# One select for four heads of a diagonal tile, and the second batch's reciprocals spread behind other requests

## The diff under test

On a diagonal tile GpSimd waits for all four heads' exponentials and runs one select over the four heads, except in step 0 of a quad, where the tile lies in two buffers and two selects remain. The semaphore rises by two at once.

In the last stage, the store of the second batch's reciprocals stays in chunk 1; the wait for it and the sixteen spreads move to chunk 3, behind the requests for the numerators of chunks 5, 6 and 7.

```diff
-            def spread(b):
-
+            def put_reciprocals(b):
                 sp.wait_ge(lrec_done, b + 1)
                 sp.dma_start(r_rows[bass.ds(b * H, H), :].rearrange("r (a w) -> (r a) w", w=H * CW // P), lr[:]).then_inc(r_out, 16)
+
+            def spread(b):
+
                 sp.wait_ge(r_out, (b + 1) * 16)
                 sp.wait_ge(mul_done, START + b * KT)
                 for k in range(KT):
...
                 else:
+                    put_reciprocals(0)
                     spread(0)
...
             def chunk(n, b, c):
                 if n == 1:
-                    spread(1)
+                    put_reciprocals(1)
                 if n + NX < NCHUNK:
 
                     sp.wait_ge(al_done, START + (n + 1) * KT)
                     load_numerators(1, c)
+                if n == NX - 1:
+
+                    spread(1)
...
                     c, j = STEPS[s]
                     o = (j - CT * c) * P
-                    for p in range(NPAIR):
-                        pool.wait_ge(exp_done, START + exps + s * HQ + 2 * p + 2).then_inc(pool_waited, 1)
-                        tile = (Pb[s % RING][:, 2 * p:2 * p + 2] if s else acc[0][p])[:, :, o:o + P]
+                    tiles = [Pb[s % RING][:, :, o:o + P]] if s else [acc[0][p][:, :, o:o + P] for p in range(NPAIR)]
+                    heads = HQ // len(tiles)
+                    for p, tile in enumerate(tiles):
+                        pool.wait_ge(exp_done, START + exps + s * HQ + heads * (p + 1)).then_inc(pool_waited, 1)
                         g.affine_select(out=tile, in_=tile, compare_op=ALU.is_ge, fill=0.0, base=0,
-                                        pattern=[[0, 2], [1, P]], channel_multiplier=-1).then_inc(sel_done, 1)
+                                        pattern=[[0, heads], [1, P]], channel_multiplier=-1).then_inc(sel_done, NPAIR // len(tiles))
```

## What the kernel has to compute

```python
x = L0_attn_x                                  # [2, 2048, 512] float32
xn = _layernorm(x)
q, k, v = ((xn @ W).reshape(B, T, 16, 32) for W in (Wq, Wk, Wv))
scores = einsum('bthd,bshd->bhts', q, k) * tril(ones((T, T)))   # zeroed, not -inf
attn = softmax(scores / T ** 0.5)
s = einsum('bhts,bshd->bthd', attn, v).reshape(B, T, 512) @ Wo
g = silu(layernorm(xn, gamma, beta) @ ternary(weight).T + bias)
out = x + s * g
```

## The kernel as it stood

| | |
|---|---|
| median of three executions | 1515.99 us (1511.0 to 1517.45) |
| the profiled execution's own time | 1510.48 us |
| its span | 1508.8 us, granted clock 0.995 |
| TensorE busy | 1474.0 us, 98% |
| VectorE, ScalarE, GpSimd busy | 69%, 51%, 61% |
| last stage | from 1412 us to the end |
| transfers in the last stage | 28.72 MB, mean 297 GB/s |

### Profiler output for the unedited kernel

How to read it: one execution, slowest core, us unless ns; L and a number is a source line. 1 busy time by engine, 2 the same in 40 slices (tenths; PEclk the granted TensorE clock), 3 DMA queues, 4 the chain that set the end, 5 groups by cost and what they waited for, 6 DMA issues and landing times.

```text
span 1508.8 us, 24424 instructions
## 1 busy us (share of the span) xinstructions
PE 1474.0 (98%) x8458; PEld 898.5 (60%) x8458; DVE 1045.3 (69%) x2413; ACT 772.3 (51%) x1615; POOL 922.6 (61%) x747
## 2 busy tenths in 40 slices
PE   6999999999999999999999999999999999999998
PEld 5888888888544455555555545555554554554686
DVE  7546566554688777777777777777777777773557
ACT  4333223332455666666566665666665666657311
POOL 4100000000477989888998998989998898867401
PEclk9999999999999999999999999999999999999999
DMA  6668965557834425242451533525145152123687
GB/s 206 183 179 235 264 182 170 159 161 202 229 86 109 104 54 113 84 108 54 104 127 30 136 88 74 112 68 122 44 109 134 30 112 81 51 85 128 229 291 297
DMA packets 118395, 201.25 MB, mean 133 GB/s; under 512 B 23264, under 2 KB 40800, under 8 KB 117248
## 3 DMA queue, kind: packets, MB, share of 16 engines
q1 hardware_dynamic: 118272, 199.69, 48.2%
HBM read 123.02 MB, written 76.09 MB: 132 GB/s over the span
## 4 chain that ended last, share of the span: by engine, by line
PE 83%; DVE 8%; DMA 4%; SPq 2%; ACT 2%; issue 1%; POOL 0%; ACTq 0%; DVEq 0%; POOLq 0%
PE psP L1384 21%; PE psS L1465 17%; PE psO L1488 17%; PE psM L1359 16%; PE psL L1495 6%; DVE mx L1173 3%; DVE psM L1170 2%; PE psT L1309 2%; PE psL L1504 2%; DMA out<-oo 1%; ACT acc L1053 1%; PE psD L1565 1%; DMA lc<-E 1%; SPq L716 1%; DMA r_rows<-lr 1%
## 5 line engine op out<-in xcount | busy, mean ns | idle before, releaser
L1053 ACT ACTIVATE Pb<-psS 128x512 f32<-128x512 f32 (+3 forms) x1215 | 563.6, 539 | 361.2 <-PE psS L1465 356.9
L1173 DVE TENSOR_REDUCE mx<-psM 128x1 f32<-128x512 f32 x768 | 484.7, 683 | 136.1 <-PE psM L1359 134.7
L914 POOL TENSOR_TENSOR acc<-acc,Pb 128x1024 f32<-128x1024 f32 (+2 forms) x284 | 543.5, 1943 | 39.9 <-ACT Pb L1053 31.8
L1465 PE MATMUL psS<-half 97*128 97x512 f32 (+1 forms) x1247 | 473.9, 397 | 2.1 <-ACT Pb L1053 0.9
L1359 PE MATMUL psM<-half 96*128 96x512 f32 (+3 forms) x1280 | 458.8, 384 | 10.8 <-DVE mx L1173 4.4
L1465 PEld LDWEIGHTS psS<-half 97*128 97x128 f32 x1247 | 234.8, 190 | 239.4 <-ACT Pb L1053 104.1
L1488 PE MATMUL psO<-Pb,Vs 128*32 128x512 f32 (+3 forms) x2496 | 290.5, 537 | 0.0
L1359 PEld LDWEIGHTS psM<-half 96*128 96x128 f32 x1280 | 236.2, 191 | 83.1 <-DVE mx L1173 32.9
L1170 DVE CUSTOM_DVE_ANT_0 psM<-psM,negm 128x256 f32<-128x256 f32 (+3 forms) x512 | 238.3, 518 | 59.0 <-PE psM L1359 58.5
L914 POOL TENSOR_TENSOR acc<-Pb 128x1024 f32<-128x1024 f32 x48 | 113.4, 2382 | 25.9 <-ACT Pb L1053 25.8
L1190 DVE TENSOR_TENSOR st_lo<-psP,st_hi 128x512 fp32r<-128x512 f32 x64 | 43.9, 688 | 118.0 <-ACT st_hi L1008 118.0
(11 more groups left out here) (104 smaller groups left out, 1466.3 us busy)
## 6 DMA issues: line engine op xcount, KB each, us to landing
half<-q_hi SPq DMA_DIRECT2D x32, 512.0 KB, 10.0
half<-k_hi SPq DMA_DIRECT2D x32, 512.0 KB, 10.1
q_hi<-st_hi SPq DMA_DIRECT2D x32, 256.0 KB, 4.5
q_lo<-st_lo SPq DMA_DIRECT2D x32, 256.0 KB, 4.9
gate<-gs SPq DMA_DIRECT2D x32, 256.0 KB, 2.2
k_hi<-st_hi SPq DMA_DIRECT2D x32, 256.0 KB, 2.8
k_lo<-st_lo SPq DMA_DIRECT2D x32, 256.0 KB, 3.0
v_quad<-vs SPq DMA_DIRECT2D x32, 256.0 KB, 3.3
```

Source lines behind the costliest of these rows:

```text
L914: g.tensor_tensor(to[:, :, o:], one, Pb[s % RING][:, heads, o:], ALU.add).then_inc(sum_done, 1)
L1053: a.activation(weights(s, h)[:, o:], score_bank(s * HQ + h, last)[:, o:], ACT.Exp, scale=SCALE).then_inc(exp_done, 1)
L1173: ins = v.tensor_reduce(flat[:, heads, slots], bank[:, 0:ns * w].rearrange("p (a b c) -> p a b c", a=nh, c=w), AX.X, ALU.max)
L1465: t.matmul(score_bank(n, last)[:, o:], Ks[par][j // HALF][0:MROW + 1, h, j % HALF * P:(j % HALF + 1) * P], Qs[par][c // 2][0:MROW + 1, h, ...
```

## Expected

TensorE was taken to bound the kernel. From 1515.99 us, 4.5 us net (5.4 saved in the last stage, about 1 returned by transfers), zero for the select and a little further down gave 1511 us, range 1504.5 to 1516.

## Timing with the edit

About level: a run takes 0.33% less time than it did.

| | before | after |
|---|---|---|
| median (17 executions each) | 1512.96 us | 1509.31 us |
| ratio, 95% interval | | 0.9967 (0.9956 to 0.9979), that is 5.0 us less (3.2 to 6.7) |
| span of the profiled execution | 1508.8 us | 1508.5 us |
| first matmul of the last stage | 1412.0 us | 1417.2 us |
| last stage, from there to the end | 96.8 us | 91.3 us |

The two medians themselves differ by 3.65 us, which lies inside that interval; each kernel's executions spread over some 10 us, so the size of the whole gain is known less well than its sign.

The account below looks back on a forecast made before the run.

Parts of the forecast that it names:

- The saving in the last stage: Last stage: without VectorE's stall in chunk 3, the last result comes at 1499.5 in place of 1504.86, 5.4 us saved.
- The 1 us that transfers were to give back: Last stage: transfers, then continuous, may return about 1 us of the 5.4 us saved.
- Net 4.5 us: Last stage: the gain left from 5.4 us saved after transfers return about 1 us.
- The select: Attention's diagonal tiles: one select of 0.75 us replaces two of 0.406 us; effect on time zero, within 2 us.
- off the path: Attention: GpSimd gains perhaps 7 us in 120 tiles, claimed not to set the kernel's time.
- The strongest way to be slower: Attention: first pair's release 0.35 us later reaches TensorE in a third of 120 tiles, 14 us; slower by over 0.5%: 0.06.
- The base of three executions: Whole kernel: the 1515.99 us before the change, from which the prediction took 4.5 us and leaned a little further down.

## Review

### Why the prediction was right, and which sizes were off

**Main cause.** The kernel became 5.0 us faster (ratio 0.9967, 0.9956 to 0.9979) because, in the last stage, a wait and sixteen small transfers no longer hold up a store. The sync engine used to wait 11.82 us for the second batch's reciprocals and then issue sixteen spreads in 7.49 us before it stored chunk 1. VectorE needs that store's buffer for chunk 3; it stood for 13.32 us and fell 10.25 us behind, and two further waits for late stores, in chunks 4 and 5 (3.43 and 2.72 us), kept it there. With the spreads moved alone the kernel gained as much (ratio 0.9966) and its last stage went from 96.8 to 91.3 us. With the spreads left in place but four output buffers in place of two the last stage took the same 91.3 us. So the early spreads cost time through the output buffers; what they did to the numerators of later chunks reached VectorE (9.1 us of waits) but not TensorE.

**The saving in the last stage, forecast as 5.4 us: right, measured 5.5 us.** The prediction took TensorE's step from chunk to chunk, 10.88 us, as what sets the end once the stall is gone, and compared the end that this gives with the real one. That is safer than taking the 13.32 us of VectorE's idle time for the gain. Of VectorE's 10.25 us of delay TensorE felt a gap of 3.55 us, as the low parts of the numerators that it waited for (VectorE makes them) are ready, by these two figures, about 6.7 us ahead when nothing is late. The prediction told the loss as one stall. By its length alone that stall would have shrunk to 4.1 us by chunk 5 (an estimate: VectorE gains 3.1 us with every chunk in which it waits for no store) and TensorE would not have felt it; the two waits after it made it count.

**A part that the sum held without naming it.** Only 3.55 us of the 5.5 us were idle time of TensorE. The rest, 1.9 us, was its clock. Behind the gap the granted clock was 0.75 in a stretch of 5 us, and twelve matmuls took 4.62 us in place of 2.72 us; the kernel with only the select changed showed the same (0.66, and 4.61 us). A matmul started every 0.43 us there, the lower of the two levels (1.2 GHz), and every 0.23 us before and later (2.4 GHz). The Trainium skill's page "TensorE: Matmul & The Clock Gate", in the section "Wait — 56ns, not 53.3ns?", has 426.7 ns from start to start at 512 columns for the lower level; the trace agrees, with 1495.50 to 1495.93 us. A shorter gap, of 1.1 us, in the kernel that kept the wait in chunk 1 and moved only the spreads, was followed by no drop.

**The 1 us that transfers were to give back: wrong, it measured nothing.** The prediction took 1 us off the 5.4 us for the transfers, which would then run without a pause. With the spreads behind the other requests VectorE did stall again, for 5.82 us in chunk 5, as chunk 3's store now stands behind the spreads. But nothing of it reached TensorE. Transfers were denser: in the ten microseconds that begin 35 us into the stage they moved 399 GB/s, and 137 GB/s before. Net 4.5 us was forecast; the last stage gave 5.5 us, and the whole kernel 5.0 us by the ratio and 3.65 us by the medians. That the whole comes so near 4.5 is partly luck, as its interval (3.2 to 6.7 us) could not have told 4.5 from 5.4.

**The select, forecast at zero within 2 us: right in the outcome.** With the select over four heads alone the ratio is 0.9995 (0.9982 to 1.0008). But two sizes were off. One select over four heads was put at 0.75 us and takes 0.634 us, so GpSimd gained 18.3 us by the busy time of the page (922.6 to 904.3) and not 7. By an estimate from the two lengths (406 ns for 256 elements of a partition, 634 ns for 512) a select takes about 0.18 us and 0.9 ns for each element. And "off the path" was only half true. TensorE's weight loads indeed hardly waited for selects (1.7 us in 8 times between 600 and 1400 us, 2.1 us before). But with every select run twice, 79.8 us more of GpSimd work, the kernel became 16 us slower than after the change: ScalarE then waited 12.0 us for GpSimd's sums, and TensorE's scores 12.5 us for ScalarE (0.6 us before). Less work for GpSimd bought nothing, more would have cost.

**The strongest way to be slower, 14 us from the later release of the first pair of heads to TensorE: it did not happen.** Even with every select run twice, and the tiles so released another 0.63 us later, TensorE waited for selects 2.6 us in all, as before the change.

**The time.** 1511 us was forecast and 1509.31 us measured, in a range of 1504.5 to 1516. The base of three executions (1515.99 us) was 3 us above the median of seventeen (1512.96 us); the forecast allowed for it by half a microsecond only. Executions of one kernel differ by 10 to 12 us, and in the two profiled ones the difference ahead of the last stage was attention's: after the change five of six quads, from the first's end on, take what they took before within 0.06 us, and one takes 130.46 us in place of 127.33.

### What to carry to other kernels

A wait in the one queue that issues all transfers holds up everything behind it, also a store whose buffer another engine will want. With a ring of two buffers a late store can make later ones late as well, and the engine that stalled once then has no chance to catch up, as VectorE did not in chunks 4 and 5. Put waits behind requests and stores that have no part in them, or give the buffer a deeper ring; here either took the whole loss away. Reckon the gain from the pace of the engine that sets the end, not from the idle time of the one that stalls. And an engine from which work can be taken without a gain may still have little room for more.

### What the runs showed of the hardware

- TensorE's clock dropped at different places in executions of alike attention. Before, the granted clock was 0.66 from 425 to 430 us, behind 5 us with TensorE busy for 4.15. After, it was 0.67 from 470 to 475 us, behind 5 us with 4.43 busy, and then this:

```profile
1130.00:1135.00 5.00, 4.07 (x21) 2.07 (x19) 2.75 (x8) 3.83 (x8) 5.00 (x3) 1.00 0.12 37
1135.00:1140.00 5.00, 4.49 (x21) 3.16 (x22) 4.09 (x17) 1.59 (x3) 5.00 (x3) 0.73 0.46 127
1140.00:1145.00 5.00, 5.00 (x22) 1.41 (x22) 1.48 (x9) 0.95 (x3) 1.78 (x2) 0.58 0.16 52
```

  These are the columns of the stretches above. Attention ended 5.2 us later after the change, 2.0 us of it in the first quad and 3.1 us in the sixth, where these two drops are; that they are the cause is inferred from the places, and is not shown. The drop at 425 us in the kernel before left it no later at 445 us. The one at 1135 us is missing in the kernel with the select alone, whose TensorE was busy for 4.29 and 4.55 us in the first two of these stretches and kept the full clock. What decides whether a short wait is followed by a drop stays open.
- A 32 KB store took 11.82 us to land when it was issued behind ten requests of 1 MB made in the 19.5 us before it, in which the queue moved about 6.8 MB (347 GB/s), while the last stage's 256 KB stores took 2.5 us (median). The Trainium skill's page "DMA: Bandwidth & Descriptors", section "Queues, rings and completion order", says that on each DMA engine descriptors are consumed in ring order; the trace agrees, as a small transfer waits for the large ones ahead of it.
- Sixteen spreads of 64 KB take the sync engine 7.49 us to issue, 0.47 us each, and 9.38 us after the change, when they stand behind other requests.
